# Loops written out on every engine, and block 0's loads moved ahead of the norms

## The chip, the cores and the metric

The kernel runs on one core of a Trainium2 chip. That core has five engines with instruction streams of their own: PE (matrix products, with PEld loading its weights), DVE (vector work), ACT (functions applied value by value), POOL (further vector work) and SP (here only DMA). They meet through semaphores alone. The metric is the device time of one execution in microseconds (us), as the median of several runs.

## The reference

The input x has 4096 tokens of 256 values. Four residual layers follow one another:

```python
x = x + _L0_attn_ref(_layernorm(x), ...)   # a memory that is trained and then asked
x = x + _L0_ffn_ref(_layernorm(x), ...)    # 8 experts, gates under 0.1 dropped
x = x + _L1_attn_ref(_layernorm(x), ...)   # 16 heads of 16, rotary positions
x = x + _L1_ffn_ref(_layernorm(x), weight) # a linear layer with sign(weight)

# the first of them
keys, queries, values = x @ Wk + bk, x @ Wq + bq, x @ Wv + bv
alr = 0.1 * sigmoid(x @ Wlr + blr)
pred = h + silu(h @ W + b), for (W1, b1), then (W2, b2)      # from h = keys
loss = sum(mean((pred - values) ** 2) * alr)                 # over all tokens
p = p * (1 - LR * WD) - LR * g / (sqrt(g * g) + EPS)         # for W1, b1, W2, b2
retrieved = the same two layers with the new parameters, from h = queries
```

The gradient is summed over all 4096 tokens, so no query can be answered before the last token's gradient is there. The attention likewise wants the keys and values of all tokens.

## The kernel before

The tokens are cut into 8 chunks of 512. The program has five parts, which follow each other on every engine.

- Loop one (SP L316, PE L605, ACT L925, POOL L1072, DVE L1169): four passes of two chunks each. Layer norm, keys, queries, values, the forward pass of the two layers, their gradients. The weight gradients add up in two banks of the matmul memory (`ps`), the queries go to a scratch tensor in HBM.
- The optimiser's step on DVE (L1220 to L1257), straight code.
- Loop two (SP L375, PE L678, ACT L971, POOL L1082, DVE L1265): again four passes of two chunks. Retrieval with the new weights, the experts, then keys, queries and values of the attention, rotary positions, and a split of keys and queries into three bf16 parts, which go to HBM (`k_parts`, `q_parts`). The values go to `v_scratch`, the stream x after two layers to `x2`. At a pass's end DVE takes each chunk's largest key norm (L1363, L1367) and copies its query norms (L1365), from which ACT makes square roots (L1023).
- The attention: 4 groups of 4 heads, 8 blocks of 512 queries each. For a block PE makes scores (L800), ACT takes exponentials of 128 by 1536 or 2048 (L1036), PE sums values by them (L807). Its first run is straight code on PE, ACT and SP. A shift per query, from the norms, is subtracted inside the scores: it is a further row of the query operand. A second run stands behind a flag and is not taken here.
- The last loop (SP L558, PE L889, ACT L1052, POOL L1099, DVE L1445): two passes of four chunks, with output projection, layer norm and sign layer.

The order of the work is the order of the code on each engine; no planner changes it. A wait such as `dve.wait_ge(C["s1"], n)` holds that engine until the semaphore has counted to n. In a loop of the language (`Fori`) the number n is worked out in a register for each pass, and a branch goes back to the loop's first instruction. The names of the waits in the listings below follow the code: `c_s1` is C["s1"], `b_q` is B["q"].

Three places matter here. The first is the beginning of DVE's pass in loop two, L1265 to L1287: for each of the two chunks it waits for ACT's sigmoids (s1, made at L981), makes `c_zs` from them (L1278), adds the queries (L1281) and so sets h1, for which PE's second layer waits (L587). Its end is `norms` (L1362 to L1368).

The second is SP's code at the head of the attention, L409 to L442. `early_keys(0)` loads most keys of group 0; then SP waits until the x2 rows are stored and until all norms are there (L414 and L415), and `load_group(0, first=True)` issues in this order: the rows of ones for the keys (L422), the first half of the values (L403), six parts of block 0's queries (L387), two rows of its shifts (L426), and, when DVE's L1384 has set `shift_s`, four first shift rows (L429). Behind that come the store of all shift rows (L431), the store of the last pass's keys and values, and the rest of the keys and values. The semaphore C["vst"] counts the chunks whose values DVE has written (L1357).

The third is ACT's loop one. The function that ACT uses needs its table; where the compiler can't know which one is loaded, as at a loop's start, it puts a load in.

Of the kernel before, what the change touches and what calls it, by code (L numbers as in the profile page):

```python
# [33 lines left out]
CH = 512  # L34
NC = T // CH
# [5 lines left out]
GH = 4  # L41
# [29 lines left out]
def build(nc, t_in, rope_cos, rope_sin, ident_in, heads_in, out):  # L71
    with ExitStack() as ctx:
# [218 lines left out]
        def _(sp):  # L291
# [24 lines left out]
            with sp.Fori(0, NC // 2 - 1) as it:  # L316
                for j in range(2):
                    sp.wait_ge(x_free, it * 2 + (j + 1))
                    load_x_b(it + 1, j)
                store_queries(it)  # L320
# [54 lines left out]
            with sp.Fori(0, NC // 2 - 1) as it:  # L375
                stores(it, ahead=True)
                store_keys(it)
                store_queries_parts(it)
# [25 lines left out]

            def early_keys(g):
                load_keys(g, slice(0, KTE * P), grp_in[g % 2])
# [4 lines left out]
            early_keys(0)  # L411
            for j in range(2):
                sp.wait_ge(c_stored[j], 16 * (NC // 2))
            sp.wait_ge(C["nq"], NC)  # L414
            sp.wait_ge(C["absq"], NC)  # L415

            def load_group(g, first):

                par = g % 2
                if not first:  # L420
                    early_keys(g)
                sp.dma_start(k_sb[par][SROW:QKROWS], one_d.rearrange("(r h) t -> r h t", r=3)).then_inc(grp_in[par], 16)  # L422
# [43 lines left out]
            def next_group(g, b):  # L466

                early, rest = slice(0, KTE * P), slice(KTE * P, T)
                if b == 1:
                    sp.dma_start(k_sb[g % 2][SROW:QKROWS], one_d.rearrange("(r h) t -> r h t", r=3)).then_inc(grp_in[g % 2], 16)  # L470
# [87 lines left out]
            with sp.Fori(0, NC // GC - 1) as it:  # L558
                last_layer(it, ahead=True)
# [6 lines left out]
        def _(pe):  # L566
# [38 lines left out]
            with pe.Fori(0, NC // 2) as it:  # L605
# [72 lines left out]
            with pe.Fori(0, NC // 2) as it:  # L678
# [210 lines left out]
            with pe.Fori(0, NC // GC) as it:  # L889
# [22 lines left out]
        def _(act):  # L912
# [12 lines left out]
            with act.Fori(0, NC // 2) as it:  # L925
# [45 lines left out]
            with act.Fori(0, NC // 2) as it:  # L971
# [80 lines left out]
            with act.Fori(0, NC // GC) as it:  # L1052
# [6 lines left out]
        def _(pool):  # L1059
# [12 lines left out]
            with pool.Fori(0, NC // 2) as it:  # L1072
# [9 lines left out]
            with pool.Fori(0, NC // 2) as it:  # L1082
# [16 lines left out]
            with pool.Fori(0, NC // GC) as it:  # L1099
# [6 lines left out]
        def _(dve):  # L1106
# [62 lines left out]
            with dve.Fori(0, NC // 2) as it:  # L1169
# [95 lines left out]
            with dve.Fori(0, NC // 2) as it:  # L1265
# [179 lines left out]
            with dve.Fori(0, NC // GC) as it:  # L1445
# [83 lines left out]
```

## Time and profile before

| what | value |
| --- | --- |
| median of three runs | 2911.58 us (2910.32 to 2913.12) |
| the profiled execution's own time | 2911.35 us |
| its span | 2909.5 us |
| mean granted clock of TensorE | 0.963 of full speed |
| busy over the span: PE, PEld, DVE, ACT, POOL | 91%, 38%, 28%, 71%, 6% |

The span runs from the first instruction to the last, so 1.85 us of the profiled execution's time lie around it. Busy time counts the work of an engine, not its waits, branches or register steps. SP has no work but DMA, whose issuing is shown as "SPq". A chain of waits follows the work that ended last back in time, at each step to what released it; "issue" in it is time in which the engine waited for nothing that the profile shows.

### The profile page before, as it was taken

The numbers are of one execution on the slowest core, as the hardware profiler recorded it, in microseconds if no ns is written. First come the engines' busy times: TensorE is split into PE (matmuls) and PEld (weight loads), VectorE is DVE, ScalarE is ACT, GpSimd is POOL, SyncE is SP. The second block draws the span as 40 slices with busy tenths as digits, with TensorE's granted clock in tenths as the row PEclk, the third lists the DMA queues.
The fourth block names the chain that finished last, engine by engine and source line by source line (L and its number), as shares of the span: only waits on it lengthen the run. The fifth ranks groups of instructions, "written<-read, shape, count | busy, mean of one in ns | idle before, by whom it ended". The sixth has DMA issues, their size and how long they took to land.

```text
span 2909.5 us, 61832 instructions
## 1 busy us (share of the span) xinstructions
PE 2659.7 (91%) x27180; PEld 1104.8 (38%) x27180; DVE 813.2 (28%) x1722; ACT 2061.6 (71%) x1553; POOL 177.1 (6%) x86
## 2 busy tenths in 40 slices
PE   6999787878786999999999999999999999999977
PEld 3555433333333333333333333333333333333336
DVE  4555667576765000100010001000100010001047
ACT  2333102020203999999999999999999999999950
POOL 2101003030303000000000000000000000000011
PEclk9999888888887999999999999999999999999999
DMA  3000103030305310210011102001111000000222
GB/s 118 29 29 29 43 8 123 7 123 7 109 7 107 71 19 18 45 37 18 11 24 23 33 18 45 15 11 20 29 38 33 18 16 15 11 11 17 96 78 72
DMA packets 101213, 115.03 MB, mean 40 GB/s; under 512 B 12553, under 2 KB 79379, under 8 KB 100883
## 3 DMA queue, kind: packets, MB, share of 16 engines
q1 hardware_dynamic: 99653, 110.21, 14.8%
q8 instruction: 201, 3.29, 0.5%
q10 hardware_dynamic: 1302, 1.05, 0.1%
q14 instruction: 57, 0.47, 0.1%
HBM read 68.78 MB, written 42.43 MB: 38 GB/s over the span
## 4 chain that ended last, share of the span: by engine, by line
PE 36%; issue 27%; ACT 26%; DVE 11%; SPq 0%; DMA 0%; DVEq 0%; POOL 0%; ACTq 0%; POOLq 0%
ACT room L1036 24%; PE ps L800 9%; PE ps L807 7%; PE ps L587 7%; PE ps L731 7%; PE ps L660 2%; PE ps L568 2%; DVE room L1345 1%; PE ps L700 1%; ACT room L914 1%; PE ps L893 1%; DVE room L1144 1%; DVE room L1398 1%; DVE room L1188 1%; DVE ln_stats L1123 1%
## 5 line engine op out<-in xcount | busy, mean ns | idle before, releaser
L1036 ACT ACTIVATE room<-ps 128x1536 f32<-128x1536 f32 (+1 forms) x1280 | 1849.5, 1541 | 27.8 <-PE ps L800 27.8
L800 PE MATMUL ps<-room 99*32 99x512 bf16 x16384 | 1107.1, 380 | 54.9 <-DMA room<-shq 20.5
L807 PE MATMUL ps<-room 128*32 128x512 f32 x8192 | 1060.5, 593 | 9.5 <-DVE room L1398 8.4
L800 PEld LDWEIGHTS ps<-room 99*32 99x32 bf16 x16384 | 402.9, 95 | 1010.5 <-ACT room L1036 617.7
L1398 DVE COPY room<-ps 128x512 f32<-128x512 f32 x32 | 22.1, 692 | 1712.4 <-PE ps L807 1712.4
L914 ACT ACTIVATE room<-ps 128x1024 f32<-128x1024 f32 (+2 forms) x81 | 74.3, 933 | 562.2 <-PE ps L568 534.3
L587 PE MATMUL ps<-room 128*128 128x512 f32 x640 | 305.2, 634 | 49.5 <-DVE room L1281 27.8
L807 PEld LDWEIGHTS ps<-room 128*32 128x32 f32 x8192 | 245.4, 110 | 229.7 <-DVE room L1398 21.2
L731 PE MATMUL ps<-room 128*128 128x512 f32 x512 | 227.3, 601 | 8.4 <-DVE room L1330 8.4
L587 PEld LDWEIGHTS ps<-room 128*128 128x128 f32 x640 | 128.1, 205 | 211.0 <-issue 177.9
L568 PE MATMUL ps<-ident,room 128*128 128x128 f32 (+2 forms) x650 | 101.4, 308 | 91.0 <-DVE room L1144 49.6
L731 PEld LDWEIGHTS ps<-room 128*128 128x128 f32 x512 | 96.8, 192 | 136.4 <-issue 108.6
L1102 POOL TENSOR_TENSOR room<-room,bo 128x1024 f32<-128x1024 f32 x8 | 21.7, 2732 | 1893.8 <-issue 1877.3
L568 PEld LDWEIGHTS ps<-ident,room 128*128 128x128 f32 (+2 forms) x650 | 84.2, 159 | 126.6 <-DVE room L1144 64.2
L1330 DVE SCALAR_TENSOR_TENSOR room<-ps,room 128x256 f32<-128x256 f32 x256 | 109.8, 479 | 79.4 <-PE ps L731 78.8
L1403 DVE RECIPROCAL room<-room 128x512 f32<-128x512 f32 x32 | 107.3, 3353 | 1.1
L1089 POOL TENSOR_TENSOR room<-room 128x1024 f32<-128x1024 f32 x16 | 34.9, 2178 | 482.6 <-ACT room L914 482.6
L981 ACT ACTIVATE room<-ps,bcol 128x512 f32<-128x512 f32 x32 | 19.9, 685 | 54.0 <-PE ps L587 54.0
L660 PE MATMUL ps<-room 128*128 128x256 f32 x256 | 57.0, 381 | 1.0 <-ACT room L914 1.0
L1188 DVE SCALAR_TENSOR_TENSOR room<-ps,bcol,room 128x512 f32<-128x512 f32 x32 | 22.5, 746 | 107.4 <-ACT room L949 100.1
L660 PEld LDWEIGHTS ps<-room 128*128 128x128 f32 x256 | 48.3, 190 | 10.0 <-ACT room L914 1.9
L1076 POOL TENSOR_TENSOR room<-room 128x1024 f32<-128x1024 f32 x16 | 37.7, 2357 | 236.5 <-DVE room L1194 236.5
(126 smaller groups left out, 1033.5 us busy)
## 6 DMA issues: line engine op xcount, KB each, us to landing
room<-q_parts SPq DMA_DIRECT2D x192, 64.0 KB
room<-k_parts SPq DMA_DIRECT2D x24, 384.0 KB
room<-in_L_attn_x SPq DMA_DIRECT2D x16, 512.0 KB, 3.9
v_scratch<-room SPq DMA_DIRECT2D x8, 1024.0 KB, 4.9
room<-v_scratch SPq DMA_DIRECT2D x8, 1024.0 KB, 9.4
attn_scratch<-room SPq DMA_DIRECT2D x256, 32.0 KB, 1.9
room<-attn_scratch SPq DMA_DIRECT2D x16, 512.0 KB, 7.6
k_parts<-room SPq DMA_DIRECT2D x48, 128.0 KB, 3.2
```

The source lines that it names most:

```text
L568: return pe.transpose(dst, src, ident[0:k, 0:k])
L587: i = pe.matmul(ps[:, 2 * n + m, :], w[:, k, m * P:(m + 1) * P], x[:, k, :], start=(k == 0), stop=(k == KH - 1))
L660: i = pe.matmul(ps[:, bank, m * D:(m + 1) * D], left[:, s, m * P:(m + 1) * P], right[:, s, :], start=False, stop=False, skip_group_check=True)
L731: i = pe.matmul(ps[:, n % 4, :], c_xnT[j][:, k, s * P:(s + 1) * P], ew[:, k, 2 * p:2 * p + 2, :].rearrange("p e n -> p (e n)"), start=(k = ...
L800: mm = pe.matmul(ps[VW * c:VW * (c + 1), bank_of(n) + i, :], k_sb[par][0:QKROWS, h, keys], q_sb[j][0:QKROWS, h, :], start=True, stop=True)
L807: mm = pe.matmul(ps[VW * h:VW * (h + 1), ACC, :], v_sb[par][:, t, h * VW:(h + 1) * VW], prob[:, place(t * GH + h), :], start=(t == 0), sto ...
L914: return act.activation(dst, src, ACT.Copy)
L1036: act.activation(prob[:, ring:ring + SIZES[n], :], ps[:, bank:bank + SIZES[n], :], ACT.Exp, scale=DK ** -0.5).then_inc(exp_s, 1)
L1188: i = dve.scalar_tensor_tensor(zs[j][:, m, :], ps[:, banks[j] + m, :], col(b, m), s[j][:, m, :], ALU.add, ALU.mult)
L1330: dve.scalar_tensor_tensor(c_x[j][:, s, :], ps[:, (n + i) % 4, e * D:(e + 1) * D], wt[j][:, s, 2 * p + e:2 * p + e + 1], c_x[j][:, s, :], ...
L1398: dve.tensor_copy(o_sb, ps[:, ACC, :]).then_inc(o_s, 1)
L1403: dve.reciprocal(r_sb, r_sb).then_inc(r_s, 1)
```

## The change

All loops of the first run are Python loops now, so their passes stand in the program one behind the other, and each wait has a constant instead of a register. This is done on SP, PE, ACT, POOL and DVE for loop one, loop two and the last loop, 15 loops in all. Line numbers behind the first of them are higher by up to 6: DVE's L1278 becomes L1284, its L1367 becomes L1373.

On SP, at the head of the attention, three things stand earlier: the rows of ones directly behind the early keys; the first half of the values behind the waits for the stored x2 rows; and the six query parts and two shift rows behind a new wait for C["vst"], ahead of the waits for the norms. A small function `load_key_ones` holds what was written twice.

```diff
@@ -372,7 +372,7 @@
             for j in range(2):
                 load_x(0, j)
-            with sp.Fori(0, NC // 2 - 1) as it:
+            for it in range(NC // 2 - 1):
                 stores(it, ahead=True)
...
@@ -402,6 +402,9 @@
+            def load_key_ones(g):
+                sp.dma_start(k_sb[g % 2][SROW:QKROWS], one_d.rearrange("(r h) t -> r h t", r=3)).then_inc(grp_in[g % 2], 16)
+
...
@@ -409,8 +412,13 @@
             for j in range(2):
                 sp.wait_ge(ck_out[j], KV_OUT * (NC // 2))
             early_keys(0)
+            load_key_ones(0)
             for j in range(2):
                 sp.wait_ge(c_stored[j], 16 * (NC // 2))
+            load_values(0, slice(0, KT1), v_in[0])
+            sp.wait_ge(C["vst"], NC)
+            load_query_parts(0, 0, 0)
+            sp.dma_start(q_sb[0][SROW + 1:QKROWS], sh_d[1:3, 0:GH, 0:CH]).then_inc(q_in[0], 16)
             sp.wait_ge(C["nq"], NC)
             sp.wait_ge(C["absq"], NC)
 
@@ -419,11 +427,9 @@
                 par = g % 2
                 if not first:
                     early_keys(g)
-                sp.dma_start(k_sb[par][SROW:QKROWS], one_d.rearrange("(r h) t -> r h t", r=3)).then_inc(grp_in[par], 16)
-                load_values(g, slice(0, KT1), v_in[par])
+                    load_key_ones(g)
+                    load_values(g, slice(0, KT1), v_in[par])
                 if first:
-                    load_query_parts(g, 0, 0)
-                    sp.dma_start(q_sb[0][SROW + 1:QKROWS], sh_d[1:3, 0:GH, 0:CH]).then_inc(q_in[0], 16)
                     sp.wait_ge(shift_s, 1)
...
@@ -1262,7 +1268,7 @@
             dve.wait_ge(one_s, 3)
-            with dve.Fori(0, NC // 2) as it:
+            for it in range(NC // 2):
                 def ready(name, j):
                     dve.wait_ge(C[name], it * 2 + (j + 1))
```

The listings show the instructions in the order in which they stand, with the semaphores that each waits for; `room` stands for the kernel's buffers in on-chip memory, `ps` for the matmul memory.

**Listing 1.** DVE, the end of a pass of loop two and the beginning of the next one. Before, the end and the step back:

```order
L1357 TENSOR_TENSOR room<-ps,room 128x16x16 x3
L1363 TENSOR_REDUCE kmax<-ps 16x1 [waits c_np]
L1365 COPY room<-ps 16x512 [waits c_np]
L1367 TENSOR_TENSOR kmax<-kmax 16x1 [waits kmax_neg]
L1265 REGISTER_ALU [waits kmax_neg]
L1265 COMPARE_AND_BRANCH
```

DVE, before, the beginning of the loop, to which that branch goes:

```order
L1265 UNCONDITIONAL_BRANCH [waits updated,ones_set]
L1265 ISA
L1278 SCALAR_TENSOR_TENSOR room<-ps,bcol,room 128x512 [waits c_s1]
L1278 SCALAR_TENSOR_TENSOR room<-ps,bcol,room 128x512
L1281 TENSOR_TENSOR room<-room 128x1024 [waits c_zs1]
L1267 REGISTER_ALU [waits c_h1]
L1278 SCALAR_TENSOR_TENSOR room<-ps,bcol,room 128x512 [waits c_s1]
```

DVE, with the change, the end of the first pass and the beginning of the second:

```order
L1363 TENSOR_TENSOR room<-ps,room 128x16x16 x3
L1369 TENSOR_REDUCE kmax<-ps 16x1 [waits c_np]
L1371 COPY room<-ps 16x512 [waits c_np]
L1373 TENSOR_TENSOR kmax<-kmax 16x1 [waits kmax_neg]
L1284 SCALAR_TENSOR_TENSOR room<-ps,bcol,room 128x512 [waits c_s1,kmax_neg]
L1284 SCALAR_TENSOR_TENSOR room<-ps,bcol,room 128x512
L1287 TENSOR_TENSOR room<-room 128x1024 [waits c_zs1]
L1284 SCALAR_TENSOR_TENSOR room<-ps,bcol,room 128x512 [waits c_s1,c_h1]
```

The register steps and the branch are gone, and the instructions of the second pass stand directly behind those of the first.

**Listing 2.** SP, the head of the attention. Before:

```order
L395 DMA room<-k_parts 16x4x3072 [waits kv_out_1,kv_out_0]
L395 DMA room<-k_parts 16x4x3072 x5
L422 DMA room<-ones_rows 3x16384 [waits c_nq,c_absq,x2_stored_1,x2_stored_0]
L403 DMA room<-v_scratch 128x16x128
L387 DMA room<-q_parts 16x4x512 x6
L426 DMA room<-shift_rows 2x4x512
L429 DMA room<-shq 1x16x32 [waits shift_rows_set]
L429 DMA room<-shq 1x16x32 x3
L431 DMA shift_rows<-shq 16x4096 [waits shift_rows_set]
```

SP, the same place with the change:

```order
L395 DMA room<-k_parts 16x4x3072 [waits kv_out_1,kv_out_0]
L395 DMA room<-k_parts 16x4x3072 x5
L406 DMA room<-ones_rows 3x16384
L403 DMA room<-v_scratch 128x16x128 [waits x2_stored_1,x2_stored_0]
L387 DMA room<-q_parts 16x4x512 [waits c_vst]
L387 DMA room<-q_parts 16x4x512 x5
L421 DMA room<-shift_rows 2x4x512
L435 DMA room<-shq 1x16x32 [waits shift_rows_set,c_absq,c_nq]
L435 DMA room<-shq 1x16x32 x3
L437 DMA shift_rows<-shq 16x4096 [waits shift_rows_set]
```

Ten loads stand ahead of the waits for the norms (c_nq, c_absq) that stood behind them; the four first shift rows keep their place.

**Listing 3.** ACT in loop one. Before, the beginning of every pass:

```order
L925 UNCONDITIONAL_BRANCH [waits bias_cols]
L925 ISA
L914 ACT_TABLE_LOAD
L914 ACTIVATE room<-ps 128x1024 [waits b_xT]
```

ACT, before, further on in the same pass, ahead of the learning rate's sigmoids:

```order
L939 ISA [waits b_q]
L941 ACTIVATE room<-ps,bcol 128x512 [waits q_out_0]
L941 ACTIVATE room<-ps,bcol 128x512
L941 ACTIVATE room<-ps,bcol 128x512 [waits q_out_1,b_q]
L941 ACTIVATE room<-ps,bcol 128x512
L945 ACT_TABLE_LOAD
L945 ACTIVATE room<-ps,blr 128x512 [waits b_alrp] x2
```

ACT, with the change, the beginning of the second pass and the place ahead of the sigmoids:

```order
L920 ACTIVATE room<-ps 128x1024 [waits b_xT] x2
L941 ACTIVATE room<-ps,bcol 128x512 [waits b_k]
L941 ACTIVATE room<-ps,bcol 128x512
L941 ACTIVATE room<-ps,bcol 128x512 [waits b_k]
L941 ACTIVATE room<-ps,bcol 128x512
L947 ACTIVATE room<-ps,bcol 128x512 [waits q_out_0,b_q]
L947 ACTIVATE room<-ps,bcol 128x512
L947 ACTIVATE room<-ps,bcol 128x512 [waits q_out_1,b_q]
L947 ACTIVATE room<-ps,bcol 128x512
L951 ACTIVATE room<-ps,blr 128x512 [waits b_alrp] x2
```

In the second and later passes neither of the two table loads stands any more.

## Rows read from the trace of the kernel before

**Rows 1.** The page: the chain that ended last, shares by engine.

```profile
PE 36%; issue 27%; ACT 26%; DVE 11%; SPq 0%; DMA 0%; DVEq 0%; POOL 0%; ACTq 0%; POOLq 0%
```

**Rows 2.** Windows by stage: length, five engines' busy (count), clock, DMA, GB/s.

```profile
26.00:335.50 309.50, 283.66 (x984) 167.43 (x984) 165.58 (x345) 93.32 (x118) 39.20 (x21) 0.97 0.07 26
335.50:482.80 147.30, 124.56 (x336) 58.28 (x336) 100.22 (x252) 26.86 (x36) 17.63 (x10) 0.90 0.12 41
482.80:629.50 146.70, 118.98 (x321) 56.44 (x320) 96.03 (x246) 26.13 (x36) 26.65 (x13) 0.87 0.20 65
923.00:937.40 14.40, 1.90 (x20) 0.89 (x24) 4.57 (x3) 1.49 (x2) 10.92 (x5) 0.50 0.86 165
937.40:2804.00 1866.60, 1822.64 (x24560) 647.45 (x24552) 160.50 (x155) 1849.52 (x1280) 0.00 (x0) 1.00 0.13 28
```

**Rows 3.** The chain at a pass's end, 474 to 493: start, us, what.

```profile
482.77 0.06 DVEq L1265
482.83 5.66 issue
```

**Rows 4.** Timeline of DVE, 476 to 506: start, us, what [idle before, releaser].

```profile
488.60 1.41 DVE L1278 SCALAR_TENSOR_TENSOR room<-ps,bcol,room 128x512 f32<-128x512 f32 x2 [5.94 <-issue]
490.04 1.91 DVE L1281 TENSOR_TENSOR room<-room 128x1024 f32<-128x1024 f32 x1
493.78 1.41 DVE L1278 SCALAR_TENSOR_TENSOR room<-ps,bcol,room 128x512 f32<-128x512 f32 x2 [1.82 <-issue]
```

**Rows 5.** DMA queues, 482.8 to 488.6, then 482.8 to 629.5 (last row).

```profile
q1 hardware_dynamic: 1609, 2.24, 104.6%
q14 instruction: 1, 0.01, 0.3%
...
q14 instruction: 6, 0.05, 0.1%
```

**Rows 6.** Timeline of ACT from 480, of PE from 348 and from 488.

```profile
483.51 2.42 ACT L981 ACTIVATE room<-ps,bcol 128x512 f32<-128x512 f32 x4
...
350.90 7.13 PE L587 MATMUL ps<-room 128*128 128x512 f32 x16 [0.63 <-DVE room L1281]
...
492.01 9.01 PE L587 MATMUL ps<-room 128*128 128x512 f32 x16 [9.05 <-DVE room L1281]
```

**Rows 7.** Windows with the granted clock behind a pass's end.

```profile
484.00:488.00 4.00, 0.00 (x0) 0.00 (x0) 0.00 (x0) 1.93 (x4) 3.92 (x3) 0.70 1.06 386
492.00:496.00 4.00, 3.99 (x5) 1.82 (x6) 2.19 (x3) 0.00 (x0) 1.94 (x1) 0.52 0.72 214
```

**Rows 8.** Timeline of loop one: DVE at a pass's end, ACT behind its sigmoids.

```profile
92.28 1.41 DVE L1123 BATCH_NORM_STATS2 ln_stats<-room 128x6 f32<-128x256 f32 x4 [0.56 <-DVE gb L1214]
...
127.81 1.26 ACT L949 ACTIVATE room<-ps,bcol 128x512 f32<-128x512 f32 x2 [2.75 <-PE ps L587]
```

**Rows 9.** Timeline of SP from 922, then of DVE from 918.

```profile
922.83 0.39 SPq L403 DMA_DIRECT2D room<-v_scratch  x1
923.27 6.90 SPq L387 DMA_DIRECT2D room<-q_parts  x6
...
930.55 2.51 SPq L429 DMA_DIRECT2D room<-shq  x4
...
995.08 2.66 SPq L387 DMA_DIRECT2D room<-q_parts  x6
...
918.76 1.40 DVE L1357 TENSOR_TENSOR room<-ps,room 128x256 f32<-128x256 f32 x4
...
924.93 3.07 DVE L1385 TENSOR_SCALAR shq<-shq,kmax 16x3584 bf16<-16x3584 bf16 x1
```

**Rows 10.** The chain at the attention's head, 920 to 938.

```profile
923.27 4.56 SPq L387
...
932.47 2.83 DMA room<-shq
```

**Rows 11.** Timeline of DVE in loop two's first pass.

```profile
386.41 0.19 DVE L1311 SCALAR_TENSOR_TENSOR room<-room 128x32 f32<-128x32 f32 x1 [0.18 <-DVE room L1310]
```

More of the change, by code:

```diff
@@ L374, in _ @@
                 load_x(0, j)
-            with sp.Fori(0, NC // 2 - 1) as it:
+            for it in range(NC // 2 - 1):
                 stores(it, ahead=True)
@@ L469, in next_group @@
                 if b == 1:
-                    sp.dma_start(k_sb[g % 2][SROW:QKROWS], one_d.rearrange("(r h) t -> r h t", r=3)).then_inc(grp_in[g % 2], 16)
+                    load_key_ones(g)
                 if 1 <= b <= NPROD:
@@ L556, in last_layer @@
                     sp.dma_start(x_rows(out[0], it * GC + j), g_out[j]).then_inc(g_stored[j], 16)
-            with sp.Fori(0, NC // GC - 1) as it:
+            for it in range(NC // GC - 1):
                 last_layer(it, ahead=True)
@@ L602, in _ @@
             pe.wait_ge(sgn_s, 3)
-            with pe.Fori(0, NC // 2) as it:
+            for it in range(NC // 2):
                 def done(name, j):
@@ L677, in _ @@
             pe.wait_ge(w1p_s, 1)
-            with pe.Fori(0, NC // 2) as it:
+            for it in range(NC // 2):
                 def done(name, j, per=1, extra=0):
@@ L886, in _ @@
                 attention(1)
-            with pe.Fori(0, NC // GC) as it:
+            for it in range(NC // GC):
                 def token_major(j, x, w):
@@ L924, in _ @@
                 act.sem_inc(q_out[j], 16)
-            with act.Fori(0, NC // 2) as it:
+            for it in range(NC // 2):
                 def ready(name, j):
@@ L970, in _ @@
             act.wait_ge(upd_s, 2)
-            with act.Fori(0, NC // 2) as it:
+            for it in range(NC // 2):
                 def ready(name, j):
@@ L1049, in _ @@
                 attention(1)
-            with act.Fori(0, NC // GC) as it:
+            for it in range(NC // GC):
                 for j in range(GC):
@@ L1070, in _ @@
             pool.tensor_copy(headsel[:], head_f32[:]).then_inc(w1p_s, 1)
-            with pool.Fori(0, NC // 2) as it:
+            for it in range(NC // 2):
                 for n, s in ((1, s1), (2, s2)):
@@ L1080, in _ @@
                 pool.memset(vst[j].rearrange("p s (h w) -> p s h w", w=VW)[:, :, :, 0:DK], 1.0).then_inc(one_s, 1)
-            with pool.Fori(0, NC // 2) as it:
+            for it in range(NC // 2):
                 for i, (src, parts) in enumerate(((c_kr, parts_k), (c_qr, parts_q))):
@@ L1098, in _ @@
                 pool.wait_ge(g_again, 48 * GC)
-            with pool.Fori(0, NC // GC) as it:
+            for it in range(NC // GC):
                 for j in range(GC):
@@ L1166, in _ @@
             dve.scalar_tensor_tensor(wsgn[:], turned, 0.0, wlt, ALU.is_gt, ALU.subtract).then_inc(sgn_s, 1)
-            with dve.Fori(0, NC // 2) as it:
+            for it in range(NC // 2):
                 def ready(name, j):
@@ L1264, in _ @@
             dve.wait_ge(one_s, 3)
-            with dve.Fori(0, NC // 2) as it:
+            for it in range(NC // 2):
                 def ready(name, j):
@@ L1444, in _ @@
                 dve.sem_inc(g_stored[j], 16)
-            with dve.Fori(0, NC // GC) as it:
+            for it in range(NC // GC):
                 def ready(name, j):
```

## The prediction

> **What bounds the kernel now.** I read the chain of waits first, by engine [rows 1]: PE 36%, "issue" 27%, ACT 26%, DVE 11%. No engine is the bound all the way, and more than a quarter of the chain is time in which an engine waited for nothing that the profile shows. So I cut the span into its stages [rows 2]. In the attention (937.4 to 2804) ACT is busy 1849.5 of 1866.6 us: nothing here touches its instructions, so the change can only move the point at which it begins. In loop one (26 to 335.5) PE is busy 283.7 of 309.5 us, nearly full. A pass of loop two takes 146.7 us (one of three like rows stands), with PE busy 119.0 and DVE 96.0: neither is full, one hands the work to the other, and a stall of either is late for all. From 923 to 937.4 PE does 1.9 us of work in 14.4: it waits for the attention to begin.
>
> **The ends of loop two's passes.** Next I read the chain and the timeline of DVE where one pass ends. The branch of L1265 takes 0.06 us, and behind it stand 5.66 us of "issue" [rows 3]; DVE works again at 488.60, after 5.94 us idle [rows 4]. Between 482.8 and 488.6 the data queue holds the DMA engines at 104.6% and one packet of the instruction queue moves [rows 5]. I take the idle time for the fetch of code to which DVE jumped back. The loop has four passes, so this stands three times; listing 1 of the change shows the program going from L1373 straight to L1284, without register step and branch.
>
> The Trainium skill agrees with that reading (Runtime: NRT & Kernel Launch, section Instruction fetch mechanics: fetch ahead is sequential, and a taken branch to code outside the held pages must fetch it before it goes on); the trace has 5.94 us here and 0.56 us at loop one's end [rows 4, 8]. Against it speaks its page Advanced Engine Details and Errata, section Control Flow Timing, about 51 ns for a branch and 108 ns for one that compares: by that alone three ends would give 0.3 us, and the whole change 5.8. The row on the branch is even shorter, 0.06 us, but the 5.66 us behind it are what goes, so the sum below does not use that figure.
>
> What is late next: L1278 needs ACT's sigmoids. ACT runs four from 483.51 in 2.42 us, so the first two are done at 484.72 [rows 6]. DVE can start at 484.75 instead of 488.60, 3.85 us earlier. From DVE's start to PE's second layer are 3.41 us now (488.60 to 492.01), and I keep that, with L1281's 1.91 us in it. PE then starts at 488.16.
>
> PE's 16 matmuls took 9.01 us here and 7.13 us in the first pass [rows 6]. The granted clock tells why [rows 7]: a mean of 0.70 from 484 to 488 means full speed (2.4 GHz) until 485.6 and half (1.2 GHz) behind it, and 0.52 from 492 to 496 means half speed until 495.8. PE stopped at 482.96 (its 9.05 us idle end at 492.01) and would now start at 488.16, still behind the fall at 485.6. So it starts at 1.2 GHz again, and I keep 9.01. If it started at full speed, 1.88 us more would be won at each end; if the clock came back 1.7 us later than here (an estimate, about half of the 3.8 us that it took), 0.85 would be lost. An end is worth 3.85 us, between 3.0 and 5.7; three are worth 11.55, between 9.0 and 17.2. The second gap, 1.82 us ahead of 493.78 [rows 4], goes too but gives nothing: with 1.41 and at most 1.91 us of work behind it the second half was ready by 497.1, and PE, whose last eight matmuls take half of 7.13 us, asks for it at 492.01 + 9.01 - 3.57 = 497.45.
>
> **Loop one, the last loop, the register steps: nothing.** At a pass's end in loop one DVE idles 0.56 us [rows 8] while PE works off weight gradients and two layer norms are still ahead of need. ACT loses both table loads in each later pass (listing 3); the one ahead of the sigmoids lies before 2.75 us in which ACT waits for PE [rows 8], and is hidden as long as that wait is longer than a load. The last loop has one jump back over a body as short as loop one's. If all four jumps counted, 4 x 0.56 = 2.2 us; I take 0. The register steps ahead of waits run while the instruction before them works, so I count 0 for them as well. Where written-out code crosses into a new stretch that has to be fetched, the first pass shows what it costs: 0.18 us at L1311 [rows 11].
>
> **The head of the attention.** Before, SP waits for the last norms (c_nq, c_absq), and only then issues ones, values, six query parts, two shift rows and, when DVE's L1384 is done, four first shift rows. The six take 6.90 us from 923.27 [rows 9], of which the first alone takes 4.56 [rows 10]; the same six take 2.66 us at 995.08, where no values go ahead of them [rows 9], so the 4.56 is a wait behind the 1 MB of values issued at 922.83. After the change ones and values go out when the x2 rows are stored, while SP would otherwise stand idle until the norms. The query parts wait for c_vst only (listing 2), which DVE's L1357 sets at 918.76 + 1.40 = 920.16 [rows 9]. Six at 0.44 and 0.33 for the shift rows are done at 923.2. Behind this new wait stand only the parts, the shift rows and the first shift rows, all wanted by the same start of PE. The first shift rows wait for L1384, whose successor L1385 begins at 924.93 [rows 9]: so they start at 925.0 instead of 930.55, 5.55 us earlier. Issue and landing of the four are the same, the last landing in 2.83 us [rows 10]. PE begins at 929.95 instead of 935.5. SP's later work (shift row store, last keys, the other half of keys and values) moves by about the same, since L1385 ends at 928.0, and PE asks for that half only in mid-block.
>
> If the first issue still took 4.56 us, the six would be done at 920.2 + 6.9 + 0.3 = 927.4 and the gain would be 3.1. If the landing got shorter, as values no longer move beside it, perhaps 0.5 us more. I take 5.5, between 3.1 and 6.0.
>
> **The sum.** 11.55 + 5.5 = 17.05 us off the profiled execution's 2911.35 (span 2909.5 and 1.85 around it) gives 2894.3. That execution is 0.23 us under the median of 2911.58, so I predict 2894.5. With the terms' bounds 12.1 to 23.2 it lies between 2888.4 and 2899.5.
>
> **Rivals.**
> - The head's long first issue stays (a wait of SP's own that has nothing to do with the values): the sum is 14.65, the time 2897. For it: a first issue that is long, [rows 10], is seen behind a big load, but why is not seen. Chance 0.13.
> - Only the head gains: DVE stands at each end for code that is fetched in line as well, because the data queue fills the DMA engines [rows 5]. 2911.6 - 5.5 = 2906.1. Against it: running straight on, DVE stood 0.18 us [rows 11], though with idle DMA engines. Chance 0.08.
> - The clock gives more: the first pass, entered without a jump, had a mean granted clock of 0.90, the later ones 0.87 [rows 2]. If each of the three got 0.90, up to 0.03 x 146.7 = 4.4 us more per pass, 13.2 in all: 2881. For it: shorter idle stretches of PE; against it: PE would still idle 5.2 us at each end. Chance 0.11.
> - Slower: DVE waits for its code throughout. Six packets of the instruction queue moved in a pass of loop two [rows 5], for 424 listed instructions; the written-out part has about 1515, so some 21 packets, an estimate. At 1.82 us each, what the second gap [rows 4] took, they cost 38 us, more than the gain of 17: 2933. It decides from 0.8 us a packet on; the 0.18 us of [rows 11] speaks against it. Chance 0.05.
>
> **How the numbers follow.** The forecast has 0.63. The range 2884 to 2902 holds it, the first rival and the upper part of the clock's case; the second rival (2906) and the slower one lie outside, and so does half of the clock's case. Within 0.2% (5.8 us) a measurement of this kernel can hardly be told from no change, so the line is 2905.8. The second rival stands on it. Half of it counts as faster and half as the same: faster 0.63 + 0.13 + 0.11 + 0.04 = 0.91, same 0.04, slower 0.05.
>
> **What would show it.** In the new trace DVE's idle time between L1373 and L1284 should be about 2 us, ended by ACT's sigmoids and not by "issue". PE's second layer should start about 5 us after its first ended, still slower than 7.13 us. The passes of loop two should take about 143 us. SP's six query parts should start at c_vst and take 2.7 us, and PE's first scores should start about 7 us after DVE's last L1373 ends (12.6 now). Loop one and the attention should be as long as before. The prediction is wrong if DVE still idles over 4 us at the ends, if the granted clock of loop two moves by more than 0.02, or if gaps of DVE ended by "issue" appear inside the passes.

## The result, and the profile after

The changed kernel takes 2895.4 us (median of five runs, 2894.38 to 2895.98), the kernel before 2911.48 in the same comparison. The ratio is 0.9949, with a 95% interval of 0.9935 to 0.9962, 16 us less by the medians. The prediction took 0.2% as the least change that can be told from none; the whole interval lies below 0.998, so the gain is clear of that.

The profiled execution of after has a span of 2894.2 us against 2909.5. To see where the 15.3 us went I cut both spans at the same events: the end of the optimiser's step on DVE, the start of the last row of `norms` in each pass of loop two (L1367 before, L1373 after), PE's first scores, and SP's last issue of the attention's results. Each entry is the distance between two such starts.

| stage, us | before | after | difference |
| --- | --- | --- | --- |
| start to the optimiser's end | 340.32 | 340.11 | -0.21 |
| loop two, first pass | 140.70 | 142.15 | +1.45 |
| loop two, second pass | 146.73 | 143.09 | -3.64 |
| loop two, third pass | 146.76 | 143.29 | -3.47 |
| loop two, fourth pass | 146.77 | 143.35 | -3.42 |
| head of the attention | 14.22 | 7.84 | -6.38 |
| attention | 1873.22 | 1873.72 | +0.50 |
| the rest | 100.78 | 100.65 | -0.13 |

First the end of a pass, in the timeline of DVE (start, us, engine, line, operation, count, idle time before and what ended it):

```profile
482.26 1.63 DVE L1373 TENSOR_TENSOR kmax<-kmax 16x1 f32<-16x1 f32 x1
486.11 1.41 DVE L1284 SCALAR_TENSOR_TENSOR room<-ps,bcol,room 128x512 f32<-128x512 f32 x2 [2.21 <-ACT room L987]
487.55 1.59 DVE L1287 TENSOR_TENSOR room<-room 128x1024 f32<-128x1024 f32 x1
489.18 1.41 DVE L1284 SCALAR_TENSOR_TENSOR room<-ps,bcol,room 128x512 f32<-128x512 f32 x2
```

Of the 5.94 us of [rows 4] 2.21 are left, and ACT's sigmoids end them, no longer "issue"; the second gap is gone as well. Over all of loop two the waits of DVE at this line (engine, line, what it waited for: us in total, times, longest) were, before:

```profile
DVE room L1278 <- issue: 23.0, 6, 6.0
DVE room L1278 <- ACT room L981: 21.1, 10, 7.7
```

and after:

```profile
DVE room L1284 <- ACT room L987: 33.0, 13, 7.1
```

So 23.0 us of "issue" went, and 11.9 us more of waiting for ACT took its place. PE shows the other half of the exchange, in its own timeline of after:

```profile
489.20 9.62 PE L593 MATMUL ps<-room 128*128 128x512 f32 x16 [5.55 <-DVE room L1287]
```

It waits 5.55 us instead of 9.05 [rows 6], and its second layer is slow all the same, 9.62 us where 7.13 is full speed. From the start of DVE's last row to the start of this layer are 6.94 us, where 10.99 were: 4.05 won, of which the layer itself gives back 0.61.

At the attention's head SP's timeline now reads:

```profile
881.24 0.39 SPq L403 DMA_DIRECT2D room<-v_scratch  x1
910.89 2.67 SPq L387 DMA_DIRECT2D room<-q_parts  x6
913.60 0.29 SPq L421 DMA_DIRECT2D room<-shift_rows  x1
915.80 2.50 SPq L435 DMA_DIRECT2D room<-shq  x4
```

and the chain of waits there:

```profile
917.71 1.66 DMA room<-shq
...
919.83 1.92 PE ps L806 x16
```

The six query parts take 2.67 us instead of 6.90, and the last first shift row lands in 1.66 us instead of 2.83 [rows 9, 10]. Of the 6.38 us, 5.46 are the earlier start of the first shift rows (3.81 us behind the start of DVE's last row instead of 9.27) and 1.17 the landing; 0.25 went again between the landing and PE's first scores.

The +1.45 us of the first pass show in PE's timeline, most plainly at the second gate product. Before, and after:

```profile
378.75 1.88 PE L700 MATMUL ps<-room 128*8 128x512 f32 x4 [0.77 <-ACT room L914]
```

```profile
377.89 3.33 PE L706 MATMUL ps<-room 128*8 128x512 f32 x4 [0.77 <-ACT room L920]
```

The same four matmuls take 1.45 us longer, behind the same wait of 0.77 us. That this equals the whole difference of the pass is an accident: counted from the optimiser's end they began 0.65 us earlier than before, and the key products near the pass's end take 9.45 us instead of 8.82. The window from 376 to 382 has a mean granted clock of 0.97 before and 0.72 after (length, busy time of PE, PEld, DVE, ACT, POOL with counts, clock, DMA share, GB/s):

```profile
376.00:382.00 6.00, 4.66 (x20) 2.13 (x20) 0.70 (x4) 2.76 (x4) 0.00 (x0) 0.97 0.01 3
```

```profile
376.00:382.00 6.00, 5.23 (x18) 1.84 (x16) 0.57 (x3) 1.76 (x3) 0.00 (x0) 0.72 0.00 0
```

Cut finer, the clock of after is 1.00 from 376 to 378 and 0.57 from 378 to 382, over the product; before, it is 1.00 from 377 to 382.

### The profile page after: what moved, and what is told of

It reads as the page before. It is cut to its first block, busy times and chain, and to the rows that moved or that the text cites. A ratio compares the mean times of both kernels' runs of the same rounds, so it can differ in the third digit from the quotient of the medians.

```text
span 2894.2 us, 60485 instructions
## 1 busy us (share of the span) xinstructions
PE 2664.7 (92%) x27180; PEld 1104.8 (38%) x27180; DVE 814.3 (28%) x1722; ACT 2051.5 (71%) x1545; POOL 180.2 (6%) x86
## 3 DMA queue, kind: packets, MB, share of 16 engines
q10 hardware_dynamic: 1302, 1.05, 0.1%
## 4 chain that ended last, share of the span: by engine, by line
PE 36%; ACT 26%; issue 25%; DVE 11%; DMA 0%; SPq 0%; DVEq 0%; ACTq 0%
ACT room L1042 24%; PE ps L806 9%; PE ps L813 7%; PE ps L593 7%; PE ps L737 6%; PE ps L666 2%; PE ps L574 2%; DVE room L1351 1%; PE ps L899 1%; ACT room L920 1%; PE ps L706 1%; DVE ln_stats L1129 1%; DVE room L1150 1%; DVE room L1404 1%; DVE room L1194 1%
## 5 line engine op out<-in xcount | busy, mean ns | idle before, releaser
L593 PEld LDWEIGHTS ps<-room 128*128 128x128 f32 x640 | 129.4, 207 | 201.3 <-issue 162.2
L737 PEld LDWEIGHTS ps<-room 128*128 128x128 f32 x512 | 96.6, 192 | 136.5 <-issue 108.6
L1007 ACT ACTIVATE room<-ps,bcol 128x512 bf16<-128x512 f32 x32 | 20.2, 683 | 46.2 <-PE ps L593 46.2
```

The lines of the kernel that those rows point to most:

```text
L593: i = pe.matmul(ps[:, 2 * n + m, :], w[:, k, m * P:(m + 1) * P], x[:, k, :], start=(k == 0), stop=(k == KH - 1))
L737: i = pe.matmul(ps[:, n % 4, :], c_xnT[j][:, k, s * P:(s + 1) * P], ew[:, k, 2 * p:2 * p + 2, :].rearrange("p e n -> p (e n)"), start=(k = ...
```

## The experiments

Each kernel was timed in five rounds against the kernel before. The stages are cut as above, and times are from the profiled executions; "idle" is DVE's idle time ahead of the first row of a pass, for the three ends. Each stage time is that of one execution.

| kernel | median, us | ratio, 95% interval | pass 1 | 2 | 3 | 4 | head | idle |
| --- | --- | --- | --- | --- | --- | --- | --- | --- |
| dve2_only | 2901.25 | 0.9960, 0.9946 to 0.9973 | 140.72 | 142.66 | 143.19 | 143.31 | 14.90 | 2.20, 2.20, 2.21 |
| head_only | 2902.94 | 0.9972, 0.9961 to 0.9983 | 140.71 | 146.74 | 146.75 | 146.78 | 7.62 | 5.71, 5.96, 6.07 |
| all_but_dve2 | 2906.05 | 0.9985, 0.9976 to 0.9994 | 142.50 | 146.79 | 146.78 | 146.76 | 7.84 | 6.01, 6.11, 5.98 |
| dve2_head | 2894.91 | 0.9944, 0.9931 to 0.9958 | 140.68 | 142.64 | 143.18 | 143.32 | 7.64 | 2.20, 2.20, 2.20 |
| values_behind | 2906.56 | 0.9982, 0.9973 to 0.9991 | 142.43 | 146.76 | 146.77 | 146.78 | 8.93 | 5.80, 5.94, 5.98 |
| stores_later | 2896.97 | 0.9950, 0.9936 to 0.9964 | 140.75 | 146.35 | 146.69 | 140.52 | 7.84 | 3.35, 3.10, 2.98 |
| roots_later | 2885.06 | 0.9908, 0.9893 to 0.9923 | 141.92 | 139.84 | 139.90 | 139.91 | 7.85 | none |
| busy_ends | 2895.26 | 0.9941, 0.9928 to 0.9955 | 142.15 | 143.22 | 143.29 | 143.33 | 7.91 | 2.20, 2.20, 2.20 |
| busy_ends5 | 2874.30 | 0.9873, 0.9856 to 0.9889 | 140.27 | 136.56 | 136.57 | 136.57 | 7.84 | 2.21, 2.21, 2.21 |
| roots_busy | 2876.05 | 0.9875, 0.9858 to 0.9891 | 140.24 | 136.69 | 136.60 | 138.97 | 7.85 | none |
| roots_busy_ln | 2877.06 | 0.9877, 0.9860 to 0.9893 | 143.56 | 136.65 | 136.66 | 136.60 | 7.88 | none |
| busy_more | 2871.97 | 0.9865, 0.9847 to 0.9882 | 139.44 | 136.54 | 136.55 | 136.55 | 7.88 | 2.21, 2.20, 2.21 |

### Which loop and which order made the gain

**DVE's loop two alone**, on the kernel before:

```diff
             dve.wait_ge(one_s, 3)
-            with dve.Fori(0, NC // 2) as it:
+            for it in range(NC // 2):
```

> The kernel before, with one loop alone written out: DVE's of loop two. Theory (the three pass ends gain because DVE no longer stands for the code it jumps back to, and no other engine's jump matters): the passes two to four of loop two shorten from 146.75 to about 143.3 us each, as they did in the full change, so the gain is about 10.5 us less the 1.45 us by which the first pass became longer there, 2901 to 2902.5; DVE's 5.94 us of issue at the ends are gone. Rival (PE's, ACT's or SP's jumps hold the same ends, and DVE's was only the longest of them): under 5 us are won, the time stays above 2906, and another engine's idle time ended by issue stands at the pass ends.

It took 2901.25 us. The three later passes lost 4.07, 3.57 and 3.46 us, 11.10 together; the first pass gained nothing, and the head stayed slow, at 14.90 us. One loop of one engine made all the gain at the pass ends; no other engine's jump holds them. The rival falls. That the time came out within the expected range is in part luck: the 1.45 us of the first pass, which the range allowed for, did not come, and 0.7 us were lost at the head.

**SP's order alone**, with all loops kept (the hunks on SP from the diff of the change, without its loops):

> The kernel before with all its loops, and SP's new order at the head of the attention alone. Theory: from the last largest-norm step of DVE (L1367) to the first scores of PE 14.2 us become 7.8 as in the full change, a gain of 6.4, so 2905.1 (2904 to 2907). Rival (the head gained because the written-out SP came to it sooner, not by the order): under 3 us, above 2908.5.

The head took 7.62 us instead of 14.22, as expected, so it is the order and not a faster SP. The whole kernel came out at 2902.94, 1 us below the expected range, since its last part took 97.06 us in the profiled execution and 100.78 before. That part's x rows, loaded from HBM, were issued in 12.42 us here and in 14.6 to 17.3 in all other kernels. Nothing in this kernel touches that part; I did not find out what makes it shorter, and it is not counted as a gain of the order.

**All but DVE's loop two** (the change with that one line turned back):

> The full change, but DVE's loop two is a loop of the language again. Theory: the pass ends are as before (5.9 us of issue on DVE), the other 14 written-out loops give nothing, and only the head's gain is left: 2905 (2903 to 2907), equal to the run with the head alone within 1.5 us. Rival (the other written-out loops, the table loads of ACT in loop one among them, are worth something): 2901 or less.

2906.05 us, in the expected range, but 3.1 us slower than the head alone where 1.5 at most was expected, with runs from 2901.98 to 2909.28. The pass ends and the head are as expected; the first pass is 1.8 us longer (142.50), with the second gate product at 3.34 us and a clock of 0.72 from 376 to 382, as in after. That pass explains 1.8 us of the 3.1; where the rest lies was not found.

**Both parts alone**, DVE's loop two and SP's order, the other 14 loops kept:

> The kernel before with only DVE's loop two written out and SP's new order at the attention's head; the other 14 loops stay loops. Theory (these 14 give nothing, the table loads of ACT in loop one among them): the stages add up from the two runs with one part each, 10.4 us from the pass ends and 6.4 from the head, 2894.5 (2892 to 2897), no slower than the full change by more than 1.5 us. Rival (they give something once the two large stalls are gone): over 2898.

2894.91 us against the full change's 2895.4: the other 14 loops are worth nothing that can be measured. The first pass is 140.68 here. Since values_behind below keeps every loop and still has 142.43, while stores_later has 14 loops written out and 140.75, the written-out code does not decide on the longer first pass. It comes and goes with where in it the clock falls. With one profiled execution of each kernel it is not shown whether that place belongs to a kernel or changes from one execution to the next.

### What the 4.56 us of the first query load were

On the kernel before, the values' load is moved behind the first shift rows; everything still waits for the norms:

```diff
                 sp.dma_start(k_sb[par][SROW:QKROWS], one_d.rearrange("(r h) t -> r h t", r=3)).then_inc(grp_in[par], 16)
-                load_values(g, slice(0, KT1), v_in[par])
+                if not first:
+                    load_values(g, slice(0, KT1), v_in[par])
                 if first:
...
                         sp.dma_start(q_sb[0][SROW:SROW + 1, h, :], shq[h:h + 1, 0:CH]).then_inc(first_shift_in, 16)
+                    load_values(g, slice(0, KT1), v_in[par])
```

> The kernel before, with one load moved at the attention's head: the 1 MB of values is issued behind the first shift rows instead of ahead of the six query parts; everything still waits for the norms. Theory (the 4.56 us of the first query part are a wait behind the values): its issue takes 0.44 us, the six take 2.7, the first shift rows start at 925.8 instead of 930.6, and PE's first scores come about 5 us earlier after DVE's last L1367 (9 us instead of 14.2); the values land later than PE asks for them, which gives some 2 us back: 2908.5 (2906 to 2910). Rival (SP's first query load is long by itself): the six still take 6.9 us and the time stays at 2911 or goes above it.

SP's timeline:

```profile
924.45 2.66 SPq L387 DMA_DIRECT2D room<-q_parts  x6
927.16 0.29 SPq L427 DMA_DIRECT2D room<-shift_rows  x1
927.49 2.51 SPq L430 DMA_DIRECT2D room<-shq  x4
930.03 0.58 SPq L403 DMA_DIRECT2D room<-v_scratch  x1
```

The six take 2.66 us as soon as the values don't go ahead of them, and the head shrinks to 8.93 us. Moving one line gives 5.3 of the 6.4 us that the early loads give. Of the 2 us that I expected to be given back in the attention, 0.9 at most are seen (1874.15 us instead of 1873.22): the kernel took 2906.56, near the lower end.

### What the 5.9 us of "issue" were

With DVE's loop kept and all else of the change, SP stores a pass's keys, values and queries only when DVE has set h1 of the next pass:

```diff
             for it in range(NC // 2 - 1):
+                if it:
+                    late_stores(it - 1)
                 stores(it, ahead=True)
-                store_keys(it)
-                store_queries_parts(it)
+            late_stores(NC // 2 - 2)
```

> As the run before it (all but DVE's loop two written out), but SP issues the stores of a pass's keys, values and queries only when DVE has set h1 of both chunks of the next pass, so that no data moves while DVE jumps back. Theory A (the jump costs 5.9 us because its code has to come through DMA engines that are full of stores): the idle time of DVE at the ends falls to about 2 us, which ACT's sigmoids ask anyway, and most of the full change's gain comes back, 2895 to 2898. Theory B (the jump itself costs that much, whatever else moves): 5.9 us stay at every end, 2905.

The data queue now takes 17.9% of the DMA engines from 482.8 to 488.6, where it took 104.6% [rows 5]. That is a mean: other transfers still fill the engines until about 483.8, and behind that they are almost idle. DVE:

```profile
486.57 1.41 DVE L1290 SCALAR_TENSOR_TENSOR room<-ps,bcol,room 128x512 f32<-128x512 f32 x2 [3.35 <-ACT room L993]
```

ACT in the same execution:

```profile
484.05 2.42 ACT L993 ACTIVATE room<-ps,bcol 128x512 f32<-128x512 f32 x4
```

The idle time is 3.35 us, neither the 2 of the one theory nor the 5.9 of the other. The row names ACT, but DVE needs only the first two of ACT's four sigmoids, done at 485.26, and starts 1.31 us later. So a jump back costs about 3 us with the stores out of its way, and 2.6 us more when the engines are full of them: both theories hold a part. The DMA records show where the 2.6 us lie. At the three ends the first packet of the instruction queue q14 begins 4.0 to 4.1 us after DVE stops in before, and 1.1 to 1.4 us after it here; from that packet to DVE's next work it is 1.9 to 2.0 us in both. The stores delay the packet; what follows it costs the same. The kernel's time, 2896.97, lies in the range of the first theory, but not in the way that it had said, as the end of this section shows.

Why loop one's jump costs 0.56 [rows 8] is seen in the DMA queues of before between 92.3 and 248, two passes:

```profile
q1 hardware_dynamic: 3200, 4.19, 7.6%
q8 instruction: 1, 0.02, 0.1%
```

Queue q14 does not occur, while it moves 6 packets in every pass of loop two [rows 5]. That queue is DVE's: with only DVE's loop two written out the second pass has 2. As no packet moves, loop one's code must still be held when DVE jumps back, and nothing has to be fetched. The Trainium skill says of the other case (Runtime: NRT & Kernel Launch, section Instruction fetch mechanics) that a taken branch to code outside the held pages waits for its fetch. The trace of loop two agrees with it, with a price of 3 to 6 us here.

The other half of this run was a surprise. With 2.6 to 3 us less idle time the second and third pass still took 146.35 and 146.69, and the fourth lost 6 us. PE's second layer starts only 2.0 us earlier than before, and takes 9.97, 10.18 and 8.53 us instead of 9.0. Two windows of 30 us, around the first layer norms and the gate of the second and of the fourth pass:

```profile
500.00:530.00 30.00, 18.60 (x58) 8.14 (x57) 18.15 (x65) 6.20 (x9) 0.00 (x0) 0.66 0.49 157
793.00:823.00 30.00, 18.92 (x64) 8.43 (x63) 20.89 (x84) 5.42 (x8) 0.00 (x0) 0.77 0.39 121
```

The granted clock is 0.66 in the one and 0.77 in the other: the second of the two gate products takes 3.58 us in the second pass and 1.88 in the fourth. Here what a shorter wait won was lost to a longer stretch at half speed, or doubled by a shorter one.

### What is late next at a pass's end

Two candidates stand in the profile of after: ACT, for which DVE waits 2.2 us, and PE's half speed.

**ACT's square roots** go behind the next pass's first sigmoids, on top of the full change:

```diff
                         i.then_inc(C[f"s{layer}"], 1)
+                    if layer == 1 and it:
+                        roots(it - 1)
...
-                for j in range(2):
-                    ready("nq", j)
-                    act.activation(shq[:, bass.ds(it * (2 * CH) + j * CH, CH)], nq[j], ACT.Sqrt).then_inc(C["absq"], 1)
```

> The full change, and on ACT the square roots of a pass's query norms stand behind the first sigmoids of the next pass. Theory (what is late next at a pass's end is ACT, which loads two tables and makes two roots ahead of the sigmoids): DVE's idle time of 2.2 us ahead of L1284 at the three ends goes to under 0.5, PE's second layer starts about 2 us earlier, and the time falls by 4 to 6.5 us, to 2889 to 2891.5. Rival (the granted clock decides the length of a pass, as the passes with later stores showed, which kept 146.5 us with 2.7 us less idle time): the idle time goes, but the passes stay at 143.2 us and the time at 2894 to 2896.

DVE goes on without a gap, and the passes take 139.9 us: 3.3 to 3.4 less each, not the 2.2 of the idle time, and 2885.06 in all, below the expected range. PE's second layer starts 4.74 us behind the start of DVE's last row instead of 6.94, and it takes 8.83 us instead of 9.62; these are 3.0 of the 3.3 at the first end, and the second of the two I had not counted:

```profile
486.37 8.83 PE L593 MATMUL ps<-room 128*128 128x512 f32 x16 [3.35 <-DVE room L1292]
```

**PE kept busy**: on the full change, further matmuls at each end, whose results nothing uses, into a bank of the matmul memory that the second layer overwrites:

```diff
+            def keep_busy(bank, count):
+                for _ in range(count):
+                    pe.matmul(ps[:, bank, :], ident[:], ew[:, 0, 0:2, :].rearrange("p e n -> p (e n)"), start=True, stop=True)
...
+                if it:
+                    pe.wait_ge(C["nq"], it * 2)
+                    keep_busy(4, 10)
                 for j in range(2):
                     done("h1", j)
                     feature_major(2 + j, w0["2"], c_h[j]).then_inc(C["z2"], 1)
```

> The full change, and at each of the three pass ends PE runs ten more matmuls of 128 by 512, into a bank that the second layer overwrites, while it waits for DVE; their results are not used. Theory (PE's second layer takes 9.6 us there instead of 7.1 because PE stood idle ahead of it and its clock fell to half): the ten take 4.5 us at full speed and are done before h1 comes, the granted clock stays at 1.0, the second layer takes 7.1 to 7.5 us, and the time falls by 6 to 8 us, to 2887.5 to 2889.5. Rival (the clock falls at that place whatever PE does there): the ten take up to 9 us, the second layer starts some 3 us later at each end, and the time rises to 2900 to 2905.

```profile
483.51 8.75 PE L684 MATMUL ps<-room,ident 128*128 128x512 f32 x20
492.09 7.03 PE L593 MATMUL ps<-room 128*128 128x512 f32 x16
```

I had mis-sized the cover: the ten calls are worked off as twenty matmuls and take 8.75 us. They held up the second layer by 2.9 us, which then took 7.03 instead of 9.62; one paid for the other, 2895.26. The granted clock is 1.00 from 482 to 499 in this run: with PE at work through the wait it does not fall, and the layer takes 7.03. So at this place the fall comes with PE's wait. With five calls, nothing else changed:

> As the run with ten further matmuls at each pass end of the full change, but with five, since ten took 8.75 us there (each is worked off as two, 0.875 us in all) and held up the second layer by 2.9 us, while the clock did stay at 1.0 and the second layer took 7.03 us. Theory (the clock at the ends falls for want of work on PE): the five end at about 488, ahead of h1, the second layer takes 7.1 us instead of 9.6, and the passes shorten by about 2.5 us to 140.8: 2887 to 2889.5. Rival (the time at full speed that is won here is lost behind it, since the stretch at half speed behind the layer norms then begins or ends otherwise): passes of 142.5 us and more, 2893 to 2896.

```profile
482.55 4.46 PE L684 MATMUL ps<-room,ident 128*128 128x512 f32 x10
488.27 7.13 PE L593 MATMUL ps<-room 128*128 128x512 f32 x16 [1.27 <-DVE room L1294]
...
509.60 3.58 PE L713 MATMUL ps<-room 128*8 128x512 f32 x4 [1.11 <-ACT room L927]
513.95 1.41 PE L574 MATMUL ps<-ident,room 128*128 128x128 f32 x12 [0.77 <-ACT room L927]
516.13 1.88 PE L713 MATMUL ps<-room 128*8 128x512 f32 x4 [0.77 <-ACT room L927]
```

2874.30 us: each later pass lost 6.5 to 6.8 us, not the 2.5 of the second layer, and the time is nearly 13 us below the expected range. The rest comes from behind the layer. The second gate product is at full speed (1.88 us), where after has:

```profile
520.41 3.58 PE L706 MATMUL ps<-room 128*8 128x512 f32 x4 [0.59 <-ACT room L920]
```

That is 1.7 us; the transposes ahead of it give 1.05 (1.41 instead of 2.46), the first matmuls of the experts 0.5, and the key products 0.9 (8.83 instead of 9.72). A window of 30 us around the gate shows the clock, first of after, then of this kernel:

```profile
500.00:530.00 30.00, 19.30 (x58) 8.46 (x57) 18.85 (x75) 5.08 (x8) 0.00 (x0) 0.66 0.22 65
```

```profile
498.00:528.00 30.00, 19.70 (x60) 8.57 (x61) 21.84 (x88) 4.96 (x7) 0.00 (x0) 0.77 0.23 72
```

The Trainium skill has this pattern (TensorE: Matmul & The Clock Gate, section HAM oscillation — how this bites in real kernels): work that comes in bursts with waits between them falls back to half speed ahead of each burst. The trace agrees: 9.62 us behind a wait of 5.55, 7.13 where the wait was filled.

**Three further runs** looked for more. The moved roots with three calls at each end:

> The run with the square roots moved, and three further matmuls (2.6 us) on PE at each pass end, where PE waits 3.35 us for DVE there. Theory: the second layer takes 7.1 us instead of 8.8, a further 1.7 us at each of three ends, 2880 (2878.5 to 2882). Rival (three matmuls do not bridge the wait, or the clock falls later in the layer instead): over 2883.

The second layer took 7.13 us, and the time is 2876.05, below the expected range. The two means don't add up: the calls give 9.0 us on top of the moved roots alone (2885.06), but the moved roots give nothing on top of five calls (2874.30). With calls behind the first layer norms as well:

> The run before it, and in every pass of loop two further matmuls on PE where it waits for the first layer norms: two behind the first chunk's transposes (gap of 2.3 us before), six behind the second's (gap of 5.95), one ahead of the gate (gap of 1.1). Theory (the stretch of 20 us at half speed there comes from PE standing idle, and what PE does in it is on the path to the gate): transposes 1.1 instead of 2.0 us, gate products 1.9 instead of 3.6, twice, so that a pass loses 3 to 5.6 us more, four times: 2858 to 2868. Rival (DVE's layer norm of the second chunk ends last there, so a faster PE waits for it): under 1.5 us a pass, above 2874.

2877.06, no gain. PE's timeline:

```profile
509.23 1.88 PE L716 MATMUL ps<-room 128*8 128x512 f32 x4 [0.25 <-ACT room L931]
514.07 1.43 PE L574 MATMUL ps<-ident,room 128*128 128x128 f32 x12 [2.96 <-DVE room L1166]
516.27 3.48 PE L716 MATMUL ps<-room 128*8 128x512 f32 x4 [0.77 <-ACT room L931]
```

The first gate product is fast now, but then PE waits 2.96 us for DVE's second layer norm, and the second product meets a fall of the clock. The rival was right: DVE ends last there. The first pass, 143.56, is 3.3 us longer than in the run before. The last run added small matmuls behind the experts to the kernel with five calls:

> As the run with five further matmuls at the pass ends, and in every pass further half-size matmuls (128 by 256, results not used) where PE waits behind the experts: two while ACT copies each chunk's gate weights (0.68 us of waiting before), three ahead of the wait for the second layer norm's transposed rows (1.11). Theory (the last stretch at half speed of a pass, behind the experts, also comes from PE waiting there): the key products behind it take 7.1 us instead of 8.8, and a pass loses 1.7 us or more, four times: 2864 to 2868. Rival (gaps of 0.7 and 1.1 us are too small a part of that stretch, and the clock falls all the same): no pass gets shorter by over 0.5 us, 2872 to 2878.

```profile
514.01 3.42 PE L713 MATMUL ps<-room 128*8 128x512 f32 x4 [0.77 <-ACT room L931]
...
584.53 7.11 PE L593 MATMUL ps<-room 128*128 128x512 f32 x16
```

The key products take 7.11 us instead of 8.83, as the theory said, and the three later passes are as long as before: the second gate product, 1.88 us without this edit, takes 3.42 here. Of 1.7 us won at one place 1.5 went at another. Its 2871.97 is the shortest time measured (a ratio of 0.9865 to the kernel before); its interval overlaps that of busy_ends5, and of the 3.0 us between the two profiled executions 1.9 lie in the last part, which the edit does not touch.

## Why the prediction was right or wrong

The forecast was 2894.5 with a range of 2884 to 2902, and 2895.4 came. Taken by its terms, against the profiled spans:

| term | forecast, us | measured, us |
| --- | --- | --- |
| three pass ends | 11.55 | 10.53 |
| head of the attention | 5.5 | 6.38 |
| first pass of loop two | 0 | -1.45 |
| loop one, attention, the rest | 0 | -0.16 |
| sum | 17.05 | 15.30 |

- **The place and the cause of the pass ends** were right: "issue" is gone, about 2 us are left and ACT ends them, PE's layer begins 5.55 us after the one ahead, and one loop alone gives it. DVE's start moved by 3.73 to 3.84 us from its last row, where 3.85 was worked out, and PE's start by 4.05, as the addition between them (L1287) got shorter, 1.59 us instead of 1.91. Mis-sized was PE's layer: it was kept at 9.01, with a longer one only in the bounds, and took 9.62 to 9.79. The term was 1.0 too high, and the bounds of 9.0 to 17.2 held it.
- **The reading of the 5.94 us** was right in kind: code is fetched. That the full data queue makes it long is true for 2.6 us of it; the other 3 stay without the stores.
- **The head**: the six loads at 2.67 us from c_vst, and SP's first shift rows 3.81 us behind the start of DVE's last row, came as worked out. The landing was mis-sized: I allowed 0.5 us for it and 1.17 came (2.83 to 1.66), so that the term left its bounds of 3.1 to 6.0 by 0.4. The first rival, a first issue that is long by itself, fell twice, in the change and in values_behind.
- **Nothing elsewhere** was the step that failed, by 1.45 us: the first pass of loop two met half speed at its second gate product and for longer at its key products. The prediction had weighed the clock for the pass ends and for the later passes alone. Why the clock falls there in some kernels stays open. That the 1.0 too much and the 0.9 too little cancel is chance, and so is the closeness of 2894.5 to 2895.4: between the profiled executions the sum was 1.75 too high.
- **The rival of the clock** was right about what there is to win and wrong that this change would win it: the clock of the later passes went from 0.87 to 0.88. Filled with work, the ends gave 21 us more, beyond the 13.2 that I had set.
- **Only the head gains, and slower by fetch throughout**: no idle time of DVE in loop two is ended by "issue", though the data queue holds 98.2% of the DMA engines from 483.9 to 487.5. No packet of DVE's code moves in that stretch; but two, at 489.41 and 631.91, come while the data queue holds 105.2% and 101.3% (the 2 us around each), and DVE does not stand for them either. Queue q14 moves 2, 4, 4 and 2 packets in the four passes, fewer than the 6 of a looped pass, where I had feared 21 in all at 1.82 us each.
- **By the branch cost of the Trainium skill** (Advanced Engine Details and Errata, section Control Flow Timing), weighed in the prediction, the change would have given an estimated 5.8 us. The profiled span fell by 15.3 us, and the measurement decides for the fetch.

## What to carry to other kernels

Before writing out every loop, look for the one whose jump back shows "issue" and instruction packets in each pass: here one loop of one engine held all that writing out 15 loops gave, and a loop whose code stays held cost 0.56 us a pass. Ahead of a latency-bound start, issue the small loads that the start waits for before the large one, or the large one much earlier. And where PE's half speed follows a wait, sum up the stages and not the gaps: a microsecond won ahead of it came out here as anything between nothing and almost three.

## What the runs showed of the hardware that I had not expected

- The issue of a 64 KB load took 0.44 us, and 4.56 directly behind a 1 MB load on the same queue; sent ahead of that load, 0.44 again.
- A jump back to code that is no longer held cost about 3 us with the DMA engines at 17.9%, 5.9 with them at 104.6%. In both, DVE went on 1.9 to 2.0 us after the packet with its code began to move.
- Five matmul calls that compute nothing of use, 4.46 us on PE at each of three places, made the kernel 21 us shorter (2895.4 to 2874.3).
- The last part of the program took 97.06 us in head_only and 100.99 in dve2_only, which do not differ there. What sets it stays open.
